# mLSTM layer: keys without padding, scores of two heads on the two row halves of TensorE, decays broadcast by DMA

**Profile.** One profiled execution on the slowest core, in us unless ns is written; L12 is line 12 of the kernel. 1 busy time (PEld: TensorE's weight loads), 2 busy tenths in 40 slices (PEclk: granted clock), 3 DMA queues, 4 the chain that ended last, 5 costly groups with the idle time before them and its releaser, 6 DMA issues.

```text
span 4340.7 us, 103015 instructions
## 1 busy us (share of the span) xinstructions
PE 4031.4 (93%) x29168; PEld 2611.6 (60%) x29168; DVE 3167.7 (73%) x9050; ACT 2476.7 (57%) x5801; POOL 1075.6 (25%) x2197
## 2 busy tenths in 40 slices
PE   7999999899997999998999899999759999999996
PEld 5888888777774555656777555555423434444435
DVE  3667666688886878866888678877656867777848
ACT  3666666455552656665555356666515756666775
POOL 1222222110003445530000144443431111111105
PEclk8999999899996999999999889999966979998999
DMA  3000000000002444430000144444020101010101
GB/s 92 1 0 0 0 0 0 1 1 0 0 0 59 90 88 87 94 66 2 0 0 0 25 95 98 93 90 81 1 42 24 32 25 32 25 32 25 34 8 39
DMA packets 114563, 150.05 MB, mean 35 GB/s; under 512 B 22900, under 2 KB 101916, under 8 KB 102428
## 3 DMA queue, kind: packets, MB, share of 16 engines
q1 hardware_dynamic: 110020, 144.54, 15.7%
q10 hardware_dynamic: 4288, 2.24, 0.2%
HBM read 108.32 MB, written 38.40 MB: 34 GB/s over the span
## 4 chain that ended last, share of the span: by engine, by line
PE 55%; DMA 12%; issue 4%; DVE 4%; POOL 3%; ACT 2%; SPq 1%; DVEq 0%; POOLq 0%; ACTq 0%
PE bank L1108 10%; PE bank L1093 9%; DMA bounce_m<-arena 8%; PE bank L1076 6%; PE bank L633 6%; PE bank L651 6%; PE bank L634 6%; PE bank L1079 3%; PE bank L641 3%; DMA arena<-bounce_m 2%; PE bank L1153 2%; PE bank L1172 1%; DVE arena L1273 1%; DMA bounce<-arena 1%; ACT arena L1203 1%
## 5 line engine op out<-in xcount | busy, mean ns | idle before, releaser
L1203 ACT ACTIVATE arena<-bank 128x512 f32<-128x512 f32 x2048 | 1160.9, 596 | 724.4 <-PE bank L1093 700.4
L1093 PE MATMUL bank<-arena 75*128 75x256 bf16 x4096 | 829.7, 286 | 59.7 <-DMA arena<-bounce_m 43.9
L1275 DVE TENSOR_REDUCE arena<-bank 128x2 f32<-128x512 f32 x1024 | 683.5, 681 | 256.3 <-PE bank L1079 239.2
L1273 DVE TENSOR_REDUCE arena<-bank 128x1 f32<-128x512 f32 x1024 | 670.9, 687 | 257.0 <-PE bank L1076 248.2
L1108 PE MATMUL bank<-arena 128*32 128x256 f32 x8192 | 690.8, 411 | 3.3 <-ACT arena L1211 2.8
L197 POOL TENSOR_TENSOR ln_rstd<-ln_var,neg_half 128x2 f32<-128x2 f32 x256 | 178.8, 698 | 1706.9 <-DVE ln_var L192 1706.0
L698 ACT ACTIVATE arena<-bank,x_w 128x128 f32<-128x128 f32 x1152 | 340.1, 367 | 431.4 <-PE bank L634 429.7
L1093 PEld LDWEIGHTS bank<-arena 75*128 75x128 bf16 x4096 | 401.2, 102 | 294.8 <-issue 74.9
L1076 PE MATMUL bank<-arena 72*128 72x512 bf16 x1024 | 437.8, 430 | 35.3 <-DMA arena<-bounce 20.9
L1079 PE MATMUL bank<-arena 72*128 72x256 bf16 x2048 | 416.9, 290 | 32.2 <-DMA arena<-bounce 25.7
L729 DVE SCALAR_TENSOR_TENSOR arena<-bank,x_w,arena 128x128 f32<-128x128 f32 x1152 | 333.6, 346 | 51.0 <-DVE arena L724 42.8
(11 more groups left out here) (172 smaller groups left out, 6765.6 us busy)
## 6 DMA issues: line engine op xcount, KB each, us to landing
arena<-bounce SPq DMA_DIRECT2D x288, 192.0 KB
arena<-bounce SPq DMA_DIRECT2D x576, 64.0 KB
bounce<-arena SPq DMA_DIRECT2D x160, 192.0 KB, 2.1
x_res<-L_attn_a_x SPq DMA_DIRECT2D x4, 1024.0 KB, 9.4
out<-x_res SPq DMA_DIRECT2D x32, 128.0 KB, 1.7
bounce_m<-arena SPq DMA_DIRECT2D x96, 24.0 KB, 7.7
arena<-bounce_m SPq DMA_DIRECT2D x96, 24.0 KB
w<-L_ffn_w SPq DMA_DIRECT2D x3, 512.0 KB, 6.6
```

What stands on the lines that cost most here:

```text
L1093: x = nc.tensor.matmul(bank[ST + (h * UH + m) % 2][:, t * T:(t + 1) * T], kk, qs[0:STACK + M_ROWS, u4, h, :], start=True, stop=True)
L1203: nc.scalar.activation(weights[:, w0:w0 + 2, :].rearrange("p t q -> p (t q)"), bank[ST + (h * UH + m) % 2][:, :], ACT.Exp).then_inc(exp_do ...
L1273: o = nc.vector.tensor_reduce(e.a_max[:, u, h * J + m:h * J + m + 1], src[:, :], X, ALU.max)
L1275: o = nc.vector.tensor_reduce(e.a_max[:, u, h * J:(h + 1) * J], src[:, :].rearrange("p (t k) -> p t k", k=T), X, ALU.max)
```

**Timings so far.**

| what | before |
|---|---|
| time, median of 3 runs | 4385.32 us (4378.88 to 4427.89) |
| span of the profiled execution | 4340.7 us |
| TensorE busy in the span | 4031.4 us (93%) |
| VectorE, ScalarE, GpSimd busy in the span | 73%, 57%, 25% |
| from 260 to 460 us, inside the mLSTM layer: TensorE busy | 199.91 of 200 us |
| same stretch: VectorE, ScalarE, GpSimd busy | 138.21, 120.64, 45.29 us |
| same stretch: granted TensorE clock, DMA share | 1.00, 0.00 |

**Reference program.**

```python
# inputs normalised; f, i: exp of linear gates; o: sigmoid gate
def step(carry, inp):
    C, n = carry
    C = ft[:, :, None, None] * C + it[:, :, None, None] * (vt[:, :, :, None] * kt[:, :, None, :])
    n = ft[:, :, None] * n + it[:, :, None] * kt
    h = jnp.einsum('bhde,bhe->bhd', C, qt)
    denom = jnp.maximum(jnp.abs(jnp.sum(n * qt, axis=-1)), 1.0)
    h = h / denom[:, :, None] * ot
```

**Patch.** Keys lie like the queries, two heads to a tile of 128 rows. The scores of two heads are issued together, each with 64 rows of the array and a bank of its own, and go to four banks in turn. The running sum F is written to HBM (8 KB per batch) and read back into all 128 partitions (1 MB per batch), both by the queue of SyncE. GpSimd adds the causal mask to it, in fp32, and ScalarE takes exp from SBUF. The bf16 pieces, the selection matmuls and the mask matmuls are gone; the constants in bf16 shrink to the identity, and two memsets at the start go.

```diff
+    S_BANK, V_BANK, Q_BANK, T_BANK = 0, 4, 6, 7
+    PAIRS = MH // 2
...
-                if live(s):
-                    k = s * MH + h
+                if live(s) and h % 2 == 0:
+                    pair = s * PAIRS + h // 2
                     if h == 0:
-                        eng.wait_ge(decay_done, s + 1)
                         copied(eng, s, ON_ACT[-1])
-                    after(eng, exp_done, k - 1)
-                    d = bank[D_BANK + h % 2]
-                    nc.tensor.matmul(d[:, 0:T], e.selb[:, h, :], e.m_decay[0:F_ROWS, u, :], start=True, stop=False)
-                    nc.tensor.matmul(d[:, 0:P], e.identb, e.maskb, start=False, stop=True)
-                    nc.tensor.matmul(d[:, T:CAUSAL], e.selb[:, h, :], e.m_decay[0:F_ROWS, u, P:T], start=True, stop=False)
-                    nc.tensor.matmul(d[:, T:CAUSAL], e.identb, e.maskb, start=False, stop=True).then_inc(d_done, 1)
-                    after(eng, p_done, k - 1)
-                    nc.tensor.matmul(bank[S_BANK + h % 2][:, 0:T], kz[:, u, h, 0:P], q[:, u, h // 2, :], start=True, stop=True)
-                    nc.tensor.matmul(bank[S_BANK + h % 2][:, T:CAUSAL], kz[:, u, h, P:T], q[:, u, h // 2, P:T], start=True, stop=True).then_inc(s_done, 1)
+                    after(eng, p_done, (pair - 1) * 2)
+                    for keys, queries, to in ((slice(0, P), slice(0, T), slice(0, T)), (slice(P, T), slice(P, T), slice(T, CAUSAL))):
+                        for i in range(2):
+                            rows = slice(i * MD, (i + 1) * MD)
+                            m = nc.tensor.matmul(bank[S_BANK + (h + i) % 4][:, to], k_[rows, u, h // 2, keys], q[rows, u, h // 2, queries], start=True, stop=True)
+                    m.then_inc(s_done, 1)
...
-                after(eng, s_done, (b - 1) * MH)
-                for half in range(2):
-                    at = slice(half * MD, (half + 1) * MD)
-                    a = nc.scalar.activation(kz[at, u, 4 * c:4 * c + 4, :].rearrange("p (i a) t -> p i a t", a=2)[:, :, half, :],
-                                             src[at, :].rearrange("p (i t) -> p i t", t=T), ACT.Copy)
+                after(eng, s_done, (b - 1) * PAIRS)
+                a = nc.scalar.activation(k_[:, u, 2 * c:2 * c + 2, :].rearrange("p i t -> p (i t)"), src[:, :], ACT.Copy)
...
-                    eng.wait_ge(d_done, k + 1)
+                        eng.wait_ge(decay_done, s + 1)
                     after(eng, p_done, k - 1)
-                    nc.scalar.activation(e.m_d[:, h % 2, 0:T], bank[D_BANK + h % 2][:, 0:T], ACT.Exp, bias=e.m_acol[:, u, 0, h:h + 1])
-                    nc.scalar.activation(e.m_d[:, h % 2, T:CAUSAL], bank[D_BANK + h % 2][:, T:CAUSAL], ACT.Exp, bias=e.m_acol[:, u, 1, h:h + 1]).then_inc(exp_done, 1)
+                    nc.scalar.activation(e.m_d[:, h % 2, 0:T], e.m_f[:, u, h, :], ACT.Exp, bias=e.m_acol[:, u, 0, h:h + 1])
+                    nc.scalar.activation(e.m_d[:, h % 2, T:CAUSAL], e.m_fd[:, u, h, :], ACT.Exp, bias=e.m_acol[:, u, 1, h:h + 1]).then_inc(exp_done, 1)
...
-                    eng.wait_ge(s_done, k + 1)
+                    eng.wait_ge(s_done, s * PAIRS + h // 2 + 1)
                     after(eng, pv_done, k - 3)
-                    nc.vector.tensor_tensor(e.m_p[:, h % 4, :], bank[S_BANK + h % 2][:, 0:CAUSAL], e.m_d[:, h % 2, :], ALU.mult).then_inc(p_done, 1)
+                    nc.vector.tensor_tensor(e.m_p[:, h % 4, :], bank[S_BANK + h % 4][:, 0:CAUSAL], e.m_d[:, h % 2, :], ALU.mult).then_inc(p_done, 1)
...
-                eng.wait_ge(decay_done, s + 1)
                 alone(eng, e)
                 nc.gpsimd.tensor_scalar(og[:, u, :, :], og[:, u, :, :], 0.5, 0.5, ALU.mult, ALU.add).then_inc(og_done, 1)
-            if live(s + 1):
-                b = s + 1
-                high, middle, low = (e.m_decay[32 * piece:32 * piece + MH, v1, :] for piece in range(PIECES))
-                eng.wait_ge(cum_done, b + 1)
-                after(eng, d_done, (b - 1) * MH)
-                after(eng, decay_done, b)
-                alone(eng, e)
-                nc.gpsimd.tensor_copy(high, e.m_cum[0:MH, v1, :]).then_inc(part_done, 1)
-                eng.wait_ge(part_done, b * 4 + 1)
-                nc.gpsimd.tensor_tensor(e.m_left[0:MH, 0, :], e.m_cum[0:MH, v1, :], high, ALU.subtract).then_inc(part_done, 1)
-                eng.wait_ge(part_done, b * 4 + 2)
-                alone(eng, e)
-                nc.gpsimd.tensor_copy(e.m_round[0:MH, :], e.m_left[0:MH, 0, :]).then_inc(part_done, 1)
-                eng.wait_ge(part_done, b * 4 + 3)
-                nc.gpsimd.tensor_tensor(e.m_left[0:MH, 1, :], e.m_left[0:MH, 0, :], e.m_round[0:MH, :], ALU.subtract).then_inc(part_done, 1)
-                eng.wait_ge(part_done, b * 4 + 4)
             if live(s - 1):
                 eng.wait_ge(hvar, s)
                 nc.gpsimd.tensor_tensor(e.m_rstd[:, :], e.m_var[:, :], e.neg_half[:, 0:J], ALU.pow).then_inc(hrstd, 1)
             if live(s + 1):
-                if live(s - 1):
-                    eng.wait_ge(hrstd, s)
-                alone(eng, e)
-                nc.gpsimd.tensor_copy(middle, e.m_round[0:MH, :])
-                nc.gpsimd.tensor_copy(low, e.m_left[0:MH, 1, :]).then_inc(decay_done, 1)
+                b = s + 1
+                mask = e.konst[:, K_MASK:K_MASK + P].unsqueeze(1).to_broadcast([P, MH, P])
+                eng.wait_ge(f_in, 16 * (b + 1))
+                after(eng, exp_done, (b - 1) * MH)
+                nc.gpsimd.tensor_tensor(e.m_fd[:, v1, :, :], e.m_f[:, v1, :, P:T], mask, ALU.add)
+                nc.gpsimd.tensor_tensor(e.m_f[:, v1, :, 0:P], e.m_f[:, v1, :, 0:P], mask, ALU.add).then_inc(decay_done, 1)
             if live(s + 3):
-                if live(s + 1):
-                    eng.wait_ge(decay_done, s + 2)
                 n.power(eng, s + 3, v1)
 
         steps(eng, *PIPE, body)
 
-    return Layer(pe=pe, act=act, dve=dve, pool=pool, res_done=res_done, count=NB)
+    def sp(eng):
+
+        def body(s, par):
+            v1 = (par + 1) % 2
+            if live(s + 1):
+                b = s + 1
+                eng.wait_ge(cum_done, b + 1)
+                after(eng, f_in, 16 * (b - 1))
+                eng.dma_start(e.bounce_f[v1], e.m_cum[0:MH, v1, :]).then_inc(f_wrote, 16)
+                after(eng, exp_done, (b - 1) * MH)
+                eng.wait_ge(f_wrote, 16 * (b + 1))
+                eng.dma_start(e.m_f[:, v1, :, :].rearrange("p h t -> p (h t)"), e.bounce_f[v1].rearrange("h t -> (h t)").partition_broadcast(P)).then_inc(f_in, 16)
+
+        steps(eng, *PIPE, body)
+
+    return Layer(pe=pe, act=act, dve=dve, pool=pool, sp=sp, res_done=res_done, count=NB)
...
-        e.m_kz = take("m_kz", [P, 2, MH, T])
+        e.m_k = take("m_k", [P, 2, MF, T])
...
-        e.m_left = take("m_left", [MH, PIECES - 1, T])
-        e.m_round = take("m_round", [MH, T], BF16)
-        e.m_decay = take("m_decay", [F_ROWS, 2, T], BF16)
+        e.m_f = take("m_f", [P, 2, MH, T])
+        e.m_fd = take("m_fd", [P, 2, MH, P])
...
+        e.bounce_f = nc.dram_tensor("bounce_f", [2, MH, T], F32, kind="Internal").ap()
```

More of the change, by code:

```diff
@@ L68 @@
 N_ROW = 640 + MHD
-K_ID, K_ROT, K_COSQ, K_SINQ, K_COSK, K_SINK, K_PERM, K_TIE = 0, 128, 256, 512, 768, 1024, 1280, 1408
+K_ID, K_ROT, K_COSQ, K_SINQ, K_COSK, K_SINK, K_PERM, K_MASK, K_TIE = 0, 128, 256, 512, 768, 1024, 1280, 1408, 1536
 N_K = K_TIE + NE * NE
-KB_ID, KB_MASK, KB_SEL = 0, 128, 128 + P
-N_KB = KB_SEL + MH * P
-F_ROWS = 72
+KB_ID = 0
+N_KB = KB_ID + P
 def shape_constants():
@@ L96, in shape_constants @@
     k[:, K_TIE:] = np.tril(np.ones((NE, NE), np.float32), -1).reshape(1, -1)
+    k[:, K_MASK:K_MASK + P] = np.where(np.arange(P)[:, None] > np.arange(P)[None, :], MASKED, 0.0)
     kb = np.zeros((P, N_KB), np.float32)
     kb[:, KB_ID:KB_ID + P] = np.eye(P)
[L99 to L103, removed]
     return k, np.ascontiguousarray(kb.view(np.uint16).reshape(P, N_KB, 2)[:, :, 1])
@@ L246, in mlstm @@
     bias_done = sem("m_bias")
-    part_done = sem("m_part")
+    f_wrote = sem("m_f_wrote")
+    f_in = sem("m_f_in")
     acol_ps = sem("m_acol_ps")
@@ L252, in mlstm @@
     og_done = sem("m_og")
-    d_done = sem("m_d")
     s_done = sem("m_s")
@@ L270, in mlstm @@
     res_done = sem("m_res")
-    D_BANK, S_BANK, V_BANK, Q_BANK, T_BANK = 0, 2, 4, 6, 7
+    S_BANK, V_BANK, Q_BANK, T_BANK = 0, 4, 6, 7
+    PAIRS = MH // 2
     ON_ACT = [("g", 0), ("q", 0), ("q", 1), ("v", 0), ("v", 1), ("k", 0), ("k", 1)]
@@ L285, in copied @@
             eng.wait_ge(dve_done, b * len(ON_DVE) + ON_DVE.index(unit) + 1)
-    q, kz, v, og = e.m_q, e.m_kz, e.m_v, e.m_og
+    q, k_, v, og = e.m_q, e.m_k, e.m_v, e.m_og
     def pe(eng):
@@ L489, in body @@
                     eng.wait_ge(act_done, b * len(ON_ACT) + 1)
-                    after(eng, decay_done, b - 1)
+                    after(eng, f_wrote, 16 * (b - 1))
```

(4 more changed lines are left out.)

**Outcome.** Slower: a run takes 2.8% more time than it did.

| | before | after |
|---|---|---|
| time, median of 4 runs | 4382.10 us (4337.00 to 4427.89) | 4500.78 us (4456.15 to 4555.37) |
| ratio to before | | 1.028, 95% interval 1.020 to 1.036 |
| span of the profiled execution | 4340.7 us | 4454.3 us |
| first to last residual addition of the mLSTM layer (31 batch lengths) | 109.2 to 844.0: 734.8 us | 100.6 to 956.2: 855.6 us |

The kernel became slower. From the last of them to the end of the span are 3,497 us before and 3,498 us after, and the spans differ by 113.6 us, so the loss lies in this layer.

The account below looks back on a forecast made before the run. A once-per-batch ring through the decays, not TensorE, was to bound the mLSTM layer: 20.8 us plus about 0.5 of signals, 21.3 instead of 24.2, saving about 90 us over 32 batches. Predicted 4,295 us, range 4,235 to 4,370.

Parts of the forecast that it names:

- the path of the decays: Per batch, the first exponential waits for its decays; GpSimd's two masked additions there were put at 4.1 us by estimate.
- some 16.7 us busy per batch: VectorE's predicted busy time per batch in the mLSTM layer, said to stay below the 21.3 us bound.
- The ring: mLSTM layer, closed once per batch: first exponential, gate scan, HBM write, broadcast, GpSimd's additions, signals; 21.3 us, the bound.
- the broadcast of 1 MB: Running sum read back from HBM into all partitions; 9.4 us per batch if as quick as the loads of x.
- The write to HBM: Running sum written out after the scan, before it is read back; about 2 us per batch.
- the forecast's own sum: Per batch: 5.3 us to scan end, write 2, broadcast 9.4, additions 4.1, signals about 0.5; 21.3 us in all.
- The pace that was forecast: mLSTM layer at 21.3 us per batch instead of 24.2, saving 2.9 us each, about 90 us over 32 batches.
- The four bf16 matmuls per head: TensorE, mLSTM layer: their removal was to save 0.28 us per head, 2.2 us per batch.
- The two row halves: Scores on TensorE, 0.71 us per head: half goes if both work at once, 2.8 us per batch; in turns, nothing.
- TensorE alone: TensorE's own work in the mLSTM layer after the change: 19.2 to 22.0 us per batch.
- The way to the other side: Broadcast takes 15 us instead of 9.4, reading the same 8 KB 128 times; 27 us per batch, kernel about 4,470 us.

**Why the prediction was wrong.**

The prediction was 4,295 us and faster; measured were 4,501 us, 2.8% slower than before. The main cause is that GpSimd's two long additions hold up VectorE's normalisation, and with it TensorE: 156.9 us of the layer.

**The main cause.** The failing step is that GpSimd's two masked additions were counted only as 4.1 us of delay in the path of the decays, while VectorE, at "some 16.7 us busy per batch", was said to stay below the bound: that GpSimd could make VectorE's own instructions longer was put at nothing. The additions take 4.8 us per batch, and an fp32 normalisation of VectorE from SBUF to SBUF that meets one lasts until it is done: 128x512 went from 0.54 us to 2.29 us at the median, and TensorE, which transposes the result, stood still for it, 3.3 us in one batch of the trace. With the causal mask and its additions left out the layer took 729.4 us instead of 855.6. The cost is clearest where VectorE's instructions are also put back to their old place, which removes the second cause below: there the additions cost 156.9 us (818.1 against 661.2), and cut into sixteen pieces of 128x128 they cost 3.5 us (664.7), though GpSimd then works 7.0 us per batch. So it is the length of one GpSimd instruction, at that moment, that costs, and not its work.

The Trainium skill, SBUF — State Buffer, section "SBUF: two separate sides", says that VectorE, in a mode that uses two ports, and GpSimd share a pair of ports, that whoever starts first holds it for the whole instruction, and that the other is blocked fully. The Trainium skill, VectorE: DVE Perf Modes, section "Mode 2×_2P — use both read ports for one tensor", says that an fp32 tensor_scalar from SBUF to SBUF can use both read ports. The traces agree with the blocking: 0.54 us without the additions, 2.29 us behind long ones, 0.67 us behind short ones. Which port was held they do not show.

**The second cause, which no step had.** The change drops two memsets of VectorE ahead of its loop. With its instructions two places earlier, 8 KB of instructions are fetched five times per loop iteration, and VectorE idles for 5.7 to 6.2 us at each return, once in two batches, where it idles for 0.2 to 0.6 us in the kernels without the shift. In the kernel before, that shift alone, with nothing else of the change, lengthened the layer by 45.0 us (734.8 to 779.8). In the kernel after, undoing it shortened the layer by 37.5 us with the long additions (855.6 to 818.1) and by 68.2 us without them (729.4 to 661.2): behind the larger wait, a part of the smaller one is hidden.

The Trainium skill, Runtime: NRT & Kernel Launch, section "Instruction fetch mechanics", says that an engine's instruction buffer holds two blocks of 256 instructions, and that a taken branch to a target outside them makes the engine wait for a fetch. By estimate from that page, a loop of 260 always touches two blocks and, at some places, three. The traces agree with the wait and the fetch at the branch, but the fetches are of 8 KB, where the page has blocks of 16 KiB; the measurement decides, so what is worked out from the page's sizes stays an estimate. That the place of the loop matters is shown, by moving it in both kernels; the number of blocks as the reason is argued only, and no third place was tried.

**The clock.** No step had it. TensorE without a pause was granted 1.00 before. With waits of up to 3.6 us it was granted 0.85 after, 0.90 with the fetches gone (and 0.92 with the additions gone instead), and 1.00 again with both causes gone, where its longest wait was 0.3 us. So the long waits were paid a second time, in matmuls at 1.2 GHz. How much that is can be estimated for the additions alone: with them the loop took 27.3 us per batch instead of 21.7, and TensorE's idle time grew by 3.3 of these 5.6 us. The other 2.3 us are matmuls that took longer; a granted clock of 0.90 instead of 1.00 makes 2.7 us of 27.3, by estimate.

**The ring was sized wrong and did not bind.** The prediction had a ring from the first exponential through scan, write, broadcast and additions that takes 21.3 us and sets the pace. It put 9.4 us for the broadcast of 1 MB, by the loads of x; measured were 4.6 us. The write to HBM took 1.3 us instead of 2, and the additions 4.8 us instead of 4.1. With these the forecast's own sum, 5.3 us from the first exponential to the end of the scan and 0.5 us of signals included, is 16.5 us, by estimate. In the kernel after, the additions for the next batch end at 306.6 us, and its first exponential, at 314.7 us, comes 8 us later; from the fifth batch on it never comes less than 5.7 us later, so the decays did not hold it up. The pace that was forecast, 21.3 us per batch, is near what the layer does without the two causes (21.7 to 21.9 us), but by luck: with the additions in pieces, the exponentials waited for them 0.6 us in all from 200 to 600 us, and TensorE is busy for 97% of the time.

**What was right.** The four bf16 matmuls per head are gone, 0.28 us each time. The two row halves do work at the same time, though not fully: 0.85 us for two heads instead of 1.42, so 2.3 us per batch saved where 2.8 was the upper bound. TensorE alone was put at 19.2 to 22.0 us per batch, and 21.7 was reached with both causes gone. That lies inside, but not for the reasons given: the two savings alone, 2.2 and 2.3 us, would make 19.8. Of the difference 0.6 us are idle time, and 1.3 us are matmuls that start further apart than before, such as four of a projection in 0.97 us instead of 0.87; the cause of that stays open. The way to the other side that was named, a broadcast of 15 us, was not what happened.

**Why it nets to a loss.** In the layer: 734.8 us before; without additions and fetches the rest of the change takes off 73.6 us, to 661.2. The long additions put 156.9 us on top, to 818.1, and the fetches 37.5 us, to 855.6. That is 120.8 us over before, against 113.6 us between the profiled spans.

**What to carry to other kernels.**

Work that moves to GpSimd is priced twice: by its own length, and by the VectorE instructions from SBUF to SBUF that it can meet (here an fp32 normalisation; a product that reads PSUM took its usual 0.55 us in the middle of a long addition). If it must be there, many short instructions can be better than one long one (3.5 us of cost here instead of 156.9). When a loop's profile shows idle time that no semaphore explains at its return, look at the instruction queue of the DMA: two instructions more or fewer ahead of the loop were worth 37 to 68 us here. A long wait in a kernel whose TensorE never rested can cost more than its length, since the clock can fall with it: 3.3 us of idle time cost 5.6 us per batch here.

**What the runs showed that was not expected.**

VectorE was held up by GpSimd before the change already. The sign is an addition of 8x256 between SBUF tiles, L499 before and L488 after. In the kernel before it runs beside GpSimd's splitting of the decays, which the change removes (ns, min/median/max; first before, then after):

```profile
L499 DVE TENSOR_TENSOR arena<-arena x32: 402/912/919, 39.2 to 793.5; 8x256 f32<-8x256 f32 x32
```

```profile
L488 DVE TENSOR_TENSOR arena<-arena x32: 400/402/414, 39.0 to 899.7; 8x256 f32<-8x256 f32 x32
```

The minimum beside the median gives it away: 402 against 912 ns for one and the same instruction. The trace before even shows that it can be either engine that waits. At 308.6 us GpSimd's subtraction starts first, by 0.03 us: it takes 0.66 us, and VectorE's addition 0.91. At 745.1 us both start together: VectorE's addition takes 0.40 us, and the same subtraction of GpSimd 0.94:

```profile
308.55 0.66 POOL L564 TENSOR_TENSOR arena<-arena 8x256 f32<-8x256 f32 x1
308.58 0.91 DVE L499 TENSOR_TENSOR arena<-arena 8x256 f32<-8x256 f32 x1
...
745.08 0.94 POOL L564 TENSOR_TENSOR arena<-arena 8x256 f32<-8x256 f32 x1
745.08 0.40 DVE L499 TENSOR_TENSOR arena<-arena 8x256 f32<-8x256 f32 x1
```

No run changes these two alone, but it was the sign, in the trace before, that VectorE pays for what GpSimd does.

A DMA broadcast of 1 MB, in packets of 8 KB, lands in 4.6 us, while a load of 1 MB of x, in packets of 1 KB and at the start of the program beside other loads, takes 9.4 us. No run tells which of the two differences counts.
